# GpSimd's low half of the expert activations: one instruction of 512 columns, or two of 256 in two slots

### What does this kernel compute?

```python
def step(h, xt):                     # 128 times, for each of two GRU layers
    hg = h @ Whh.T + bhh
    r = sigmoid(xr + hr); z = sigmoid(xz + hz); n = tanh(xn + r * hn)
    h_new = (1.0 - z) * n + z * h

for wg, wu, wd, wt in experts:       # 8 experts, F = 512, over 1024 tokens
    gate = silu(x @ wg.T); up = x @ wu.T
    out += wt * ((gate * up) @ wd.T)
```

### Which lines change?

`hidden_lo` is made in two instructions of 256 columns. The first is in the slot of part 0 where the whole one was, the second in the slot of part 1, in program order ahead of `silu`. In slots with a GRU step both wait for `lo_ready` of that step, the semaphore of L901. The counts of `hidden_lo_pool` double; TensorE waits for the second piece ahead of the third of the four blocks of the down products.

```diff
                         else:
-                            pe.wait_ge(hidden_lo_pool, j + 1)
+                            pe.wait_ge(hidden_lo_pool, 2 * j + 1)
...
                     for f in blocks:
                         at = slice(f * D, (f + 1) * D)
+                        if f == FB // 2 and not in_drain(chunk, e):
+                            pe.wait_ge(hidden_lo_pool, 2 * j + 2)
...
-                        wait_count(dve, hidden_lo_pool, j - 1)
+                        wait_count(dve, hidden_lo_pool, 2 * (j - 1))
...
             def low_of_hidden(c, s):
 
                 chunk, e = experts_before(c, s, 2)
-                if is_chunk(chunk) and expert_of(c, s)[2] == 0 and not in_drain(chunk, e):
-                    j = chunk * E + e
-                    pool.wait_ge(hidden_hi_ready, j + 1)
-                    wait_count(pool, y_ready, j - 1)
-                    pool.tensor_tensor(hidden_lo[:, e % 2, :], hidden[:, e % 2, :], hidden_hi[:, e % 2, :],
+                if is_chunk(chunk) and not in_drain(chunk, e):
+                    j, half = chunk * E + e, expert_of(c, s)[2]
+                    if half == 0:
+                        pool.wait_ge(hidden_hi_ready, j + 1)
+                        wait_count(pool, y_ready, j - 1)
+                    if has_step(c, s):
+                        pool.wait_ge(lo_ready, c * STEPS + s + 1)
+                    at = slice(half * F // 2, (half + 1) * F // 2)
+                    pool.tensor_tensor(hidden_lo[:, e % 2, at], hidden[:, e % 2, at], hidden_hi[:, e % 2, at],
                                        ALU.subtract).then_inc(hidden_lo_pool, 1)
```

### What does the profiler show before the change?

One profiled execution on the slowest core, in us unless ns is written; L12 is line 12 of the kernel. 1 busy time (PEld: TensorE's weight loads), 2 busy tenths in 40 slices (PEclk: granted clock), 3 DMA queues, 4 the chain that ended last, 5 costly groups with the idle time before them and its releaser, 6 DMA issues.

```text
span 362.6 us, 14164 instructions
## 1 busy us (share of the span) xinstructions
PE 307.2 (85%) x5242; PEld 261.1 (72%) x5242; DVE 288.3 (79%) x994; ACT 200.1 (55%) x694; POOL 196.9 (54%) x295
## 2 busy tenths in 40 slices
PE   2898779989989998998999899989989971588993
PEld 1787628888879887887888798878879761587322
DVE  6578894788997898889889878998999880486466
ACT  5475443556655666665666556656656661253442
POOL 5013553576666766776676666667667750350013
PEclk9999999999998999999999989999999997599667
DMA  6992000000000000000000000000000000000001
GB/s 189 420 407 107 2 3 1 2 2 5 2 5 2 0 0 0 0 0 0 0 0 0 0 0 0 0 0 0 0 0 0 3 3 1 0 2 2 0 0 60
DMA packets 3219, 11.02 MB, mean 30 GB/s; under 512 B 364, under 2 KB 1268, under 8 KB 2936
## 3 DMA queue, kind: packets, MB, share of 16 engines
q1 hardware_dynamic: 3192, 10.66, 7.7%
HBM read 10.13 MB, written 0.52 MB: 29 GB/s over the span
## 4 chain that ended last, share of the span: by engine, by line
POOL 36%; issue 32%; PE 17%; DVE 10%; ACT 2%; POOLq 1%; DMA 1%; SPq 0%; DVEq 0%; ACTq 0%
POOL silu L1264 18%; POOL hidden_lo L1255 15%; POOL gated L1287 3%; DVE parts L894 2%; PE p_n L603 2%; PE p_rz L480 2%; PE p_gu L524 2%; PE p_ym L587 1%; DVE p_n L884 1%; PE p_rz L487 1%; DVE ffn_q L1220 1%; DVE addends L888 1%; DMA gru_f<-gru 1%; PE p_rz L595 1%; ACT factors L726 1%
## 5 line engine op out<-in xcount | busy, mean ns | idle before, releaser
L524 PE MATMUL p_gu<-o_hi,gu_hi 128*128 (+1 forms) x512 | 98.8, 228 | 15.0 <-DVE hidden L945 14.8
L524 PE MATMUL p_gu<-o_hi,gu_lo 128*128 (+1 forms) x512 | 98.4, 228 | 0.0
L524 PE MATMUL p_gu<-o_lo,gu_hi 128*128 (+1 forms) x512 | 98.3, 228 | 0.0
L1264 POOL TENSOR_TENSOR silu<-gate_c,sig 128x512 f32<-128x512 f32 x63 | 80.6, 1280 | 17.9 <-ACT gate_c L775 8.6
L1287 POOL TENSOR_TENSOR gated<-state,gain 128x8 f32<-128x8 f32 x128 | 26.1, 204 | 106.9 <-DVE state L898 106.9
L524 PEld LDWEIGHTS p_gu<-o_hi,gu_hi 128*128 128x128 f16 x512 | 52.9, 103 | 19.4 <-DVE hidden L945 16.1
L480 PE MATMUL p_rz<-parts,gru_hi 128*128 128x8 f16 x512 | 46.8, 171 | 23.3 <-DVE parts L894 22.7
L480 PEld LDWEIGHTS p_rz<-parts,gru_hi 128*128 128x128 f16 x512 | 36.0, 98 | 39.5 <-DVE parts L894 33.2
L1255 POOL TENSOR_TENSOR hidden_lo<-hidden,hidden_hi 128x512 f16<-128x512 f32 x55 | 63.7, 1158 | 0.0
L726 ACT ACTIVATE factors<-p_rz 128x32 f32<-128x32 f32 (+1 forms) x133 | 28.3, 212 | 58.0 <-PE p_rz L487 55.8
L888 DVE TENSOR_TENSOR addends<-z_gate,state 128x16 f32<-128x16 f32 (+1 forms) x133 | 58.0, 436 | 0.0
(11 more groups left out here) (221 smaller groups left out, 908.9 us busy)
## 6 DMA issues: line engine op xcount, KB each, us to landing
gu_f<-gate_up SPq DMA_DIRECT2D x8, 512.0 KB, 14.1
down_f<-down SPq DMA_DIRECT2D x1, 2048.0 KB, 16.3
c_w<-cond_w SPq DMA_DIRECT2D x1, 1024.0 KB, 7.6
gru_f<-gru SPq DMA_DIRECT2D x2, 384.0 KB, 4.5
ffn_sb<-ffn SPq DMA_DIRECT2D x1, 576.0 KB, 10.2
x_tok<-x_tok SPq DMA_DIRECT2D x1, 512.0 KB, 19.4
out<-down_f SPq DMA_DIRECT2D x4, 128.0 KB, 2.0
xT_sb<-xT SPq DMA_DIRECT2D x1, 448.0 KB, 5.0
```

What stands on the lines that cost most here:

```text
L524: last = pe.matmul(bank_[:, f * D:(f + 1) * D], (gu_hi, gu_lo, gu_hi)[product][:, e, w], (x_hi, x_hi, x_lo)[product], start=product == 0, ...
L1264: pool.tensor_tensor(silu[:, e % 2, :], gate_c[:, e % 2, :], sig[:, e % 2, :], ALU.mult)\
```

### What were the times without the change?

| | |
|---|---|
| median of 3 runs | 363.88 us (363.48 to 364.84) |
| span of the profiled execution | 362.6 us |
| busy: PE, VectorE, GpSimd, ScalarE | 85%, 79%, 54%, 55% |
| `hidden_lo` on GpSimd (L1255) | 55 x 1158 ns = 63.7 us |
| `silu` on GpSimd (L1264) | 63 x 1280 ns = 80.6 us |
| `addends` on VectorE (L888) | 133 x 436 ns = 58.0 us |
| chain that ended last | GpSimd 36% (`silu` 18%, `hidden_lo` 15%), issue 32%, PE 17%, VectorE 10% |

### What was expected?

The prediction took the round of the GRU state, stretched by GpSimd holding VectorE's addends, as the bound; 0.6 + 0.05 - 0.11 is 0.54 us for about 47 experts, 26 us, gave 390 us, range 378 to 397.

### Did it help?

Change in run time: +8.3%.

The changed kernel takes 394.24 us (median of 4 runs, 392.75 to 394.81), the kernel before 364.02 us beside it (363.48 to 364.84). The ratio is 1.0826, 95% interval 1.0792 to 1.0861: about 30 us more. The profiled execution spans 392.5 us.

What follows compares the result with a forecast made beforehand.

Steps and rivals of the forecast that it cites:

- What bounds the kernel: Round of the GRU state sets the pace; GpSimd's wide instructions hold VectorE's addends, and the scans wait for them.
- The main cause: Slot of silu: 0.6 us piece moves silu's end near 184.9 us, holding addends that come at 183.71 until then.
- The gain in the other slot: Slot of the low half: shorter instruction ends before addends begin; back to the bare round, about 0.11 us gained.
- The terms and the count: Per expert 0.6 + 0.05 - 0.11 is 0.54 us; 55 experts less some eight: 47 x 0.54 = 26 us.
- VectorE does not get in between two instructions of GpSimd: At GpSimd's change from one wide instruction to the next, addends stay held; next state came 0.56 us after both.
- The way to the other side: Addends arrive between piece and silu; slots fall to bare round, 0.34 us less per expert, near 346 us; faster 0.05.

### Why the prediction came out right, and where its steps missed

A slot is one GRU step. Before the change GpSimd made the whole of `hidden_lo` in the slots of part 0 and `silu` in those of part 1.

**What bounds the kernel: right.** The claim was that the round of the GRU state sets the pace and that GpSimd stretches it, because VectorE's addends end only when GpSimd's wide instruction has ended. After the change the addends take 1.25 us in the slot where silu runs and 0.17 us in the slot where GpSimd has finished early. With silu replaced by an instruction of 8 columns and a writing of a constant, GpSimd was occupied for 1.00 us of that stretch without reading. Addends that fell wholly into the writing took 0.17 us, and the two scans behind them, which also have two inputs in SBUF, their usual 0.26 and 0.23 us. That slot fell from 2.68 to 1.82 us, and the kernel took 361.15 us in its one run, 33 us under the changed kernel and within 1% of the kernel before. So it is GpSimd's reading that holds VectorE, not its being busy. The Trainium skill, page "SBUF — State Buffer", section "Who interferes with whom", states that a VectorE instruction with two SBUF inputs contends with a GpSimd instruction that reads SBUF and not with one that only writes it. The trace agrees: 1.25 us beside silu, 0.17 us beside the writing.

**The main cause: right.** The kernel is 30 us slower because the second piece of 256 columns stands ahead of silu, in the one slot whose length silu's end already set. Silu's end moves from about 1.48 to 2.16 us behind the start of the state's low half, and the slot from 1.99 to 2.68 us. With both pieces back in the other slot the slot of silu was at 1.99 us again and the kernel took 375.65 us, 18.6 us less. What was left over the kernel before, 11.3 us, is the price of two instructions for one (1.30 us for the pair, 1.16 for the whole) and of the new wait when both stand in that slot; in the changed kernel that slot did not grow. Without the wait the changed kernel took 389.87 us, 4.4 us less, of which 2.6 us lie between the 28th step and the 128th.

**The gain in the other slot: wrong.** The prediction gave back 0.11 us per expert, the distance from the tanh's end (182.16 us) to the addends' end (182.27). That slot went from 1.88 to 1.89 us. Two things were missing. First, the scan that needs both does not begin when the tanh ends: wherever it waits for the tanh alone, it begins 0.10 us later. In the slot that was read for the sum it began 0.15 us behind the tanh,

```profile
182.31 0.26 DVE L894 TENSOR_TENSOR_SCAN parts<-factors,addends 128x48 f16<-128x48 f32 x1
```

so the hold cost 0.05 us there and not 0.11. Of the 48 slots of part 0 in chunks 2 to 7, 28 are like it. In the other 20 the scan began 0.10 to 0.11 us behind the tanh, and there was nothing to gain; one of them, from the timelines of VectorE and ScalarE:

```profile
120.49 0.37 DVE L888 TENSOR_TENSOR addends<-z_gate,state 128x16 f32<-128x16 f32 x1
...
120.91 0.26 DVE L894 TENSOR_TENSOR_SCAN parts<-factors,addends 128x48 f16<-128x48 f32 x1
```

```profile
120.62 0.19 ACT L732 ACTIVATE addends<-p_n 128x16 f32<-128x16 f32 x1 [0.38 <-DVE p_n L884]
```

The tanh ends at 120.81 us and the scan begins at 120.91: the tanh was as late as the hold.

Second, the change took the 0.05 us back. The scan ahead of the tanh runs behind `hidden` on VectorE, and in the changed kernel, as in every variant with its doubled counts in which it does not wait for silu, `hidden` begins 0.26 us behind the start of the state's low half, in the kernel before 0.20 (medians); the tanh ends 0.06 us later with it. The likely cause is the wait ahead of `hidden`, whose count became 2 * (j - 1). At that wait (L73) VectorE's sequencer works on a register in all 48 slots of the changed kernel and in 18 of the kernel before. In the kernel before, these 18 begin `hidden` at 0.25 to 0.30 us and the other 30 at 0.19 to 0.20. No run without the doubled count isolates it.

**The terms and the count.** The sum was 0.54 us for each of 47 experts, put at 26 us (47 x 0.54 is 25.4). The piece was put at 0.6 us; from its start to silu's start it takes 0.63, and the wait, put at 0.05, takes 0.06. With the 0.11 not given back, a usual expert costs 0.70 us and not 0.54 (2.68 + 1.89 - 1.99 - 1.88 = 0.70). Against that, 47 experts at the full price were too many: the 28.5 us by which the two kernels part between the 28th and the 128th step are 41 such experts (28.5 / 0.70). In the three slots of part 1 per chunk that stand beside the projection and the router, other work sets part of the length and the slot grew by only 0.24 to 0.48 us. The two errors cancelled in part, which is luck: 26 us forecast, 30 measured.

**VectorE does not get in between two instructions of GpSimd: wrong reading.** The prediction took this from a slot of the kernel before with two wide instructions in a row, where the next state came only after both. But there the addends came at 78.35 us, and the second instruction had begun at 78.18: nothing was waiting at the change. With the second piece put behind silu, the addends did wait there, and got through 0.04 us after silu's end; the kernel took 386.97 us in its one run. In the changed kernel itself the step was harmless: silu begins 0.89 us behind the start of the low half, and the addends come at 0.96 (medians). That margin of 0.06 us was luck: the prediction had reasoned that they could not get in at all.

**The way to the other side.** The prediction named, as the strongest rival, addends that get through ahead of silu, and put that at 346 us if nothing else of the round were held. The changed kernel shows the case in its last GRU steps, where only one layer runs and the round is shorter. Its timeline of VectorE there,

```profile
311.49 0.16 DVE L890 TENSOR_TENSOR addends<-z_gate,state 128x8 f32<-128x8 f32 x1
311.90 0.98 DVE L896 TENSOR_TENSOR_SCAN parts<-factors,addends 128x24 f16<-128x24 f32 x1 [0.25 <-ACT addends L734]
```

and that of GpSimd

```profile
311.55 1.27 POOL L1270 TENSOR_TENSOR silu<-gate_c,sig 128x512 f32<-128x512 f32 x1
```

show the addends through in 0.16 us, and the scan, which also has two inputs in SBUF, held until silu's end at 312.82: 0.98 us instead of 0.21 in the next slot. So winning that race does not give the slot back, because the next instruction of the round is held in its place. It is worth a part of the hold at most: the state's low half begins here, at 313.01, 0.19 us behind silu's end, and 0.52 us behind it in the usual slot of both layers (121.43 against 120.91).

### What carries over to other kernels?

Where GpSimd reads SBUF beside a recurrence on VectorE, what counts is when GpSimd's reading ends in each slot, not its busy time: cutting an instruction in two pays only if the slot that takes the second piece has slack at its end, and each cut adds its own fixed time (0.14 us here). Before a gain is booked for shortening one wait, look for the operand that comes next, with its hand-over (0.10 us here), over several slots and not in one. Ask also what the change adds ahead of other instructions of the round, a longer count at a wait included. Look also at the instructions behind the one that is held: they can be held in the same way.

### What did the runs show of the hardware that was not expected?

A VectorE instruction that waits while GpSimd reads can get through between two queued GpSimd instructions, though their records overlap by 0.04 us. With the second piece put behind silu, silu ended at 122.35 us, the addends at 122.39, and the piece is on record from 122.31. The scan behind the addends was then held by the piece and took 0.67 us instead of 0.26.

TensorE's granted clock had no part in the result that the slots show. In the changed kernel, by the table of stretches, it was 0.50 from 30 to 66 us, the lower of its levels (1.2 GHz), behind 30 us at 0.99 in which TensorE was busy for 18.80 us:

```profile
0.00:30.00 30.00, 18.80 (x230) 16.28 (x230) 18.60 (x97) 16.43 (x61) 6.08 (x25) 0.99 0.88 338
30.00:66.00 36.00, 29.52 (x383) 23.08 (x384) 28.32 (x95) 17.23 (x66) 17.64 (x28) 0.50 0.01 2
```

(stretch, length, busy us of PE, PEld, DVE, ACT and POOL with counts, granted clock, DMA share, GB/s). In the kernel before the same stretch had a clock of 1.00, and its slots were as long: those behind the 17th, 19th and 21st step took 2.90, 3.96 and 3.45 us before, 2.90, 3.96 and 3.46 after.
